# The last context normalised in halves, and the last down products unit by unit for both batches, in an attention and feed-forward kernel

### What does this kernel compute?

```
q = x^T Wq^T                      # per batch, 256 positions, 8 heads of 16
p = softmax(masked(q q^T / 4))    # 256 x 256 for each head
c = (p q) Wo^T                    # "context", then projected out
h = relu(sign(up) c * up_scale)   # 1024 hidden
y = sign(down) h * down_scale * output_scale
out = x + y
```

### Which lines change?

The context of the last batch is turned, inverted and multiplied in two halves of four heads, the first as soon as the first half's products are there; the products of the second half wait for the turn of the first, which reads the same bank. The down products of the last pair go unit by unit, both batches in each unit, each batch into its own bank as before. All four hid_lo of the last pair are formed on VectorE, each right after its hid_hi; GpSimd forms none of them.

```diff
--- before.py
+++ after.py
@@ -181,6 +181,7 @@
         context_turned, inverted, normalised = sem("context_turned"), sem("inverted"), sem("normalised")
         context_done, o_lo_done = sem("context_done"), sem("o_lo_done")
         scaled, last_hi_done, last_lo_done = sem("scaled"), sem("last_hi_done"), sem("last_lo_done")
+        last_turned, last_inverted, last_normalised = sem("last_turned"), sem("last_inverted"), sem("last_normalised")
         last_scaled, last_summed, last_stored = sem("last_scaled"), sem("last_summed"), sem("last_stored")
 
         block = ctx.enter_context(nc.Block())
@@ -189,7 +190,6 @@
 
         last_up = [ps_up, ps_ctx, ps_max[0], ps_max[1]]
         last_down = ps_exp
-        on_gpsimd = (1,)
 
         def pipeline(engine, first, slot, last):
 
@@ -448,9 +448,6 @@
 
             def last():
                 residual(B // 2 - 2)
-                for u in on_gpsimd:
-                    pool.wait_ge(last_hi_done, u + 1)
-                    hid_low(u)
                 pool.wait_ge(out_stored, 16 * (B // 2 - 1))
 
             pipeline(pool, first, slot, last)
@@ -715,6 +712,7 @@
                     pe.wait_ge(signs_made, 4 * b)
 
             def last():
+                pe.wait_ge(last_turned, 1)
                 attend(B - 1, (B - 1) % RING, 1)
 
                 left = [unit for k in range(2 * NH, 2 * NH + NH // 2) for unit in DOWN_AT.get(k, ())]
@@ -729,12 +727,9 @@
                 pe.wait_ge(o_lo_done, B)
                 for u in range(HU):
                     up(1, u, last_up[u])
-                for bi in range(2):
-                    for u in range(HU):
-                        if bi == 0 and u in on_gpsimd:
-                            pe.wait_ge(hid_lo_done, (B // 2 - 1) * HU + sum(v <= u for v in on_gpsimd))
-                        if bi == 0 and u not in on_gpsimd:
-                            pe.wait_ge(last_lo_done, sum(v not in on_gpsimd for v in range(u + 1)))
+                for u in range(HU):
+                    pe.wait_ge(last_lo_done, u + 1)
+                    for bi in range(2):
                         down(bi, u, last_down[bi][:, 0:T])
 
             pipeline(pe, first, slot, last)
@@ -1024,20 +1019,36 @@
                                             ALU.mult).then_inc(scale_made, 1)
                     dve.wait_ge(scale_made, 1)
 
+            def normalise_half(half):
+
+                columns, blocks = slice(half * T, (half + 1) * T), slice(half * BLOCKS // 2, (half + 1) * BLOCKS // 2)
+                turned = turned_context[:, columns].rearrange("p (n c) -> p n c", c=32)
+                dve.wait_ge(attended, (B - 1) * 2 + half + 1)
+                nc.vector.transpose(turned_context[:, columns], ps_ctx[:, columns]).then_inc(last_turned, 1)
+                dve.wait_ge(last_turned, half + 1)
+                nc.vector.reciprocal(inverse_sums[:, blocks], turned[:, :, DK]).then_inc(last_inverted, 1)
+                dve.wait_ge(last_inverted, half + 1)
+                inverse = inverse_sums[:, blocks].rearrange("p (n a) -> p n a", a=1)
+                nc.vector.tensor_tensor(
+                    normal_context[:, :].rearrange("p (n g c) -> p g n c", g=2, c=DK)[:, half, :, :],
+                    turned[:, :, 0:DK], inverse.broadcast_to([P, BLOCKS // 2, DK]),
+                    ALU.mult).then_inc(last_normalised, 1)
+
             def last():
                 pair = B // 2 - 1
-                for step in range(4):
-                    normalise(B - 1, step)
+                for half in range(2):
+                    normalise_half(half)
+                dve.wait_ge(last_normalised, 2)
+                nc.vector.transpose(context[:, :], normal_context[:, :]).then_inc(context_done, 1)
                 o_low(B - 1, 1, 1)
                 scale_out(pair - 1)
                 for u in range(HU):
                     tiles = slice(2 * u, 2 * u + 2)
                     dve.wait_ge(relu_done, pair * HT + (2 * u + 2))
                     nc.vector.tensor_copy(hid_hi[:, tiles, :], hidden[:, tiles, :]).then_inc(last_hi_done, 1)
-                    if u not in on_gpsimd:
-                        dve.wait_ge(last_hi_done, u + 1)
-                        nc.vector.tensor_tensor(hid_lo[:, tiles, :], hidden[:, tiles, :], hid_hi[:, tiles, :],
-                                                ALU.subtract).then_inc(last_lo_done, 1)
+                    dve.wait_ge(last_hi_done, u + 1)
+                    nc.vector.tensor_tensor(hid_lo[:, tiles, :], hidden[:, tiles, :], hid_hi[:, tiles, :],
+                                            ALU.subtract).then_inc(last_lo_done, 1)
                 for b in (B - 2, B - 1):
 
                     dve.wait_ge(down_done, b + 1)
```

### What did one profiled run look like?

One profiled execution on the slowest core, in us unless ns is written; L12 is line 12 of the kernel. 1 busy time (PEld: TensorE's weight loads), 2 busy tenths in 40 slices (PEclk: granted clock), 3 DMA queues, 4 the chain that ended last, 5 costly groups with the idle time before them and its releaser, 6 DMA issues.

```text
span 220.0 us, 5739 instructions
## 1 busy us (share of the span) xinstructions
PE 203.7 (93%) x1814; PEld 154.2 (70%) x1814; DVE 157.0 (71%) x340; ACT 141.8 (64%) x327; POOL 75.8 (34%) x100
## 2 busy tenths in 40 slices
PE   7989977978999999998999999969999999999874
PEld 3545644746888788876887788857887888676764
DVE  6790596896676977696769877965769776941483
ACT  4233516977894699477956995657846994697140
POOL 3771020003440564046502750253405640344140
PEclk9976978999999999999999999988999999999999
DMA  5369889367253535384526462571436352000011
GB/s 144 117 168 293 203 275 220 98 200 197 54 136 99 155 114 146 97 217 124 145 84 145 131 146 84 159 190 39 107 92 172 99 144 84 23 29 0 0 51 48
DMA packets 26264, 27.66 MB, mean 126 GB/s; under 512 B 3142, under 2 KB 22378, under 8 KB 26250
## 3 DMA queue, kind: packets, MB, share of 16 engines
q1 hardware_dynamic: 24906, 24.71, 42.5%
q0 software_dynamic: 880, 2.50, 3.6%
q10 hardware_dynamic: 464, 0.28, 0.5%
HBM read 17.90 MB, written 9.46 MB: 124 GB/s over the span
## 4 chain that ended last, share of the span: by engine, by line
PE 68%; SPq 9%; DMA 8%; DVE 6%; ACT 5%; issue 4%; POOL 0%; ACTq 0%; DVEq 0%; POOLq 0%
PE ps_exp L537 11%; PE ps_down L586 10%; PE ps_ctx L560 10%; PE ps_max L524 8%; PE ps_up L576 6%; PE ps_down L576 5%; DMA stack<-neg_max_rows 5%; DMA up_raw<-in_up_t 4%; PE ps_turn L477 3%; PE ps_turn L568 3%; PE ps_max L596 2%; PE ps_up L464 2%; SPq L221 2%; ACT probs L772 2%; DVE maxima L887 2%
## 5 line engine op out<-in xcount | busy, mean ns | idle before, releaser
L887 DVE TENSOR_REDUCE maxima<-ps_max 128x2 f32<-128x512 f32 x124 | 83.4, 682 | 31.2 <-PE ps_max L524 29.8
L772 ACT ACTIVATE probs<-ps_exp 128x512 f32<-128x512 f32 x124 | 73.9, 600 | 29.4 <-PE ps_exp L537 25.1
L537 PE MATMUL ps_exp<-stack 99*128 99x256 bf16 (+1 forms) x240 | 47.4, 279 | 5.6 <-DMA stack<-neg_max_rows 3.0
L418 POOL TENSOR_TENSOR hid_lo<-hidden,hid_hi 128x512 fp32r<-128x512 f32 x29 | 37.1, 1279 | 34.6 <-ACT hid_hi L787 34.1
L524 PE MATMUL ps_max<-stack 97*128 97x256 bf16 x240 | 46.4, 276 | 1.0 <-DVE maxima L887 1.0
L560 PE MATMUL ps_ctx<-probs,v_ones 128*32 128x256 f32 x512 | 35.3, 393 | 0.3 <-issue 0.2
L586 PE MATMUL ps_down<-down_sign,hid_hi 128*128 128x256 f32 x112 | 30.9, 307 | 0.0
L537 PEld LDWEIGHTS ps_exp<-stack 99*128 99x128 bf16 (+1 forms) x240 | 16.0, 99 | 20.7 <-issue 14.7
L425 POOL TENSOR_TENSOR out_all<-out_all,x_all (+1 forms) x7 | 8.9, 1271 | 59.1 <-DVE out_all L937 59.1
L586 PE MATMUL ps_down<-down_sign,hid_lo 128*128 128x256 f32 x112 | 28.1, 281 | 0.0
L524 PEld LDWEIGHTS ps_max<-stack 97*128 97x128 bf16 x240 | 23.0, 99 | 6.0 <-DVE maxima L887 2.4
(11 more groups left out here) (129 smaller groups left out, 337.9 us busy)
## 6 DMA issues: line engine op xcount, KB each, us to landing
stack<-parts_dram SPq DMA_DIRECT2D x15, 384.0 KB
stack<-parts_dram SPq DMA_DIRECT2D x45, 128.0 KB
parts_dram<-q_parts SPq DMA_DIRECT2D x15, 192.0 KB, 2.2
parts_dram<-q_parts SPq DMA_DIRECT2D x15, 128.0 KB, 1.9
parts_dram<-q_parts SPq DMA_DIRECT2D x30, 64.0 KB, 1.9
out<-out_all POOLq DMA_DIRECT2D x7, 256.0 KB, 2.6
x_all<-in_x SPq DMA_DIRECT2D x5, 256.0 KB, 2.8
up_raw<-in_up_t SPq DMA_DIRECT2D x2, 512.0 KB, 7.0
```

What stands on the lines that cost most here:

```text
L418: nc.gpsimd.tensor_tensor(hid_lo[:, 2 * u:2 * u + 2, :], hidden[:, 2 * u:2 * u + 2, :], hid_hi[:, 2 * u:2 * u + 2, :], ALU.subtract).then_ ...
L537: mm = nc.tensor.matmul(ps_exp[h % 2][:, t * T:(t + 1) * T], stack[r][0:rows, KEY, h, t * P:(t + 1) * P], stack[r][0:rows, QUERY, h, :], s ...
L772: nc.scalar.activation(probs[:, h, :], bank[:, :], ACT.Exp, scale=SCALE).then_inc(exp_done, 1)
L887: nc.vector.reduce_max(maxima[:, h // HALF, h % HALF, :], bank[:, :].rearrange("p (t k) -> p t k", t=TT), AX_X).then_inc(maxed, 1)
```

### What were the times without the change?

| | before |
|---|---|
| time, median of 3 runs (lowest to highest) | 222.8 us (221.08 to 226.0) |
| time of the profiled execution | 221.73 us |
| its span in the profile | 220.0 us |
| TensorE, products, busy | 203.7 us (93%) |
| VectorE busy | 157.0 us (71%) |
| ScalarE busy | 141.8 us (64%) |
| GpSimd busy | 75.8 us (34%) |
| mean granted clock of TensorE, as a share of full speed | 0.969 |
| share of TensorE in the chain of work that ended last | 68% |

### What did the forecast say?

At the kernel's end nothing overlaps, so one chain from last context to store sets the time. 0.45 + 0.55 + 1.6 - 0.25 - 0.35 = 2.0 us gain, giving 220.7 us, 218.8 to 222.5 us 8 times in 10.

### Did it help?

The edit saved 1.0% of the run time.

| | before | after |
|---|---|---|
| median of 22 runs (lowest to highest) | 220.77 us (218.49 to 226.0) | 218.06 us (216.39 to 221.07) |
| time of the profiled execution | 221.73 us | 220.53 us |
| its span in the profile | 220.0 us | 218.8 us |
| TensorE, products, busy | 203.7 us | 201.9 us |
| VectorE busy | 157.0 us | 157.0 us |

The ratio of the times is 0.990 with a 95% interval of 0.9868 to 0.9932; it leaves out the executions, of either kernel, that lay over 1.5% above the fastest of their kernel. The kernel became about 1% faster: 0.01 x 220.77 = 2.2 us, with the interval 1.5 to 2.9 us. The 22 runs of before include the three that were known ahead of the change, whose median was 222.8 us. The two medians lie 2.7 us apart, which is inside that interval.

The account below looks back on a forecast made before the run.

Parts of the forecast that it names:

- First half of the context early: Last batch's context on VectorE: first half's turning, inverting and multiplying move into 1.75 us of idle time, saving 0.45 us.
- the new wait of the second half's products: Last context on TensorE: second half's products wait for the first turn, which fits the idle time; no delay expected.
- Cast freed of GpSimd: Last hidden tile's splitting: VectorE takes one subtraction, about 0.6 us, loses 0.88 us of slow cast; last hid_lo 0.55 us earlier.
- The way to the other side: Slow cast not GpSimd's doing: three casts at 1.30 us, not 0.42 us; time near 223.4 us; no separate chance given.
- 8 products in place of 20 after the last hid_lo: Last down products on TensorE, unit by unit: 8 remain, 1.06 us against 2.66 us, so 1.6 us less.
- TensorE becomes the limit: Last down products: about 0.25 us of the 1.6 us gain goes because TensorE itself is then the limit.
- Scaling and adding in a queue: After the last down products: both batches' operations queue at 0.42 us each, first batch leads by 0.53 us; 0.35 us given back.

### Why was the prediction wrong in its time and right in its difference?

The time came out lower than forecast mainly because the time of the kernel before, from which the gain was taken off, was 2.0 us too high; the gain itself was forecast well. The kernel became faster because its end became shorter, from 17.11 to 15.15 us, and the largest part of that, 1.08 us, is the order of the last down products. Three pieces add almost exactly. I measured each by itself, in one profiled execution each, in kernels that changed this part alone, as the time from the start of the last score products to the end of the last addition (the drain):

| only this changed | that time | less than before |
|---|---|---|
| the down products unit by unit for both batches | 16.03 us | 1.08 us |
| all four hid_lo on VectorE | 16.56 us | 0.55 us |
| the last context in halves | 16.75 us | 0.36 us |
| sum of the three | | 1.99 us |
| the whole change | 15.15 us | 1.96 us |

Point by point:

- *First half of the context early, 0.45 us forecast.* The chain from turn to turn shrank by exactly that, from 1.95 to 1.50 us in the changed kernel. That the new wait of the second half's products would cost nothing was not quite right: these products of the second half ended about 0.05 us later, counted from the last score products, in all three kernels with the extra wait on TensorE (2.44 us after their start, against 2.38 to 2.39 us in the three kernels without it), although the turn it waits for had ended at 202.55 us and the products began at 202.87 us. With the halves alone the drain shrank by 0.36 us.
- *Cast freed of GpSimd, last hid_lo 0.55 us earlier.* Right: with the subtraction moved to VectorE alone the drain shrank by 0.55 us, and with a useless subtraction put back on GpSimd the cast took 1.52 us (0.42 us without it, 1.30 us in the kernel before) and the drain grew by 0.97 us. The way to the other side (a slow cast that was not GpSimd's doing) is refuted by it.
- *8 products in place of 20 after the last hid_lo, 1.6 us at 0.133 us a product, less 0.25 us because TensorE becomes the limit.* The net is right, 1.34 us against 1.35 us, but by two misses that cancel. From the end of the last hid_lo to the start of the last product there were 216.67 - 214.24 = 2.43 us before and 215.15 - 214.06 = 1.09 us after, 1.34 us less. Both parts were too large: with the useless subtraction put back on GpSimd the last hid_lo came so late that TensorE was ready for it, and the same stretch took 214.75 - 213.76 = 0.99 us, so the shorter row gives 1.44 us and TensorE's limit takes 0.10 us. The products start 0.12 us apart; 0.133 us came from the row's whole length, which holds the last product's own run too.
- *Scaling and adding in a queue, 0.35 us given back.* Right: from the start of the last product to the end of the last addition 1.19 us before, 1.53 us after, 0.34 us more.

The sum, 2.0 us, stands against 1.96 us in the trace and 2.2 us (1.5 to 2.9 us) by the ratio of the times, 0.990. What failed is the step that made a time of it, the base: 222.8 - 2.0 us, which is 220.8 us (the forecast has 220.7 us), with a range down to 218.8 us, against 218.06 us measured. The base was the median of three runs that themselves lay 4.9 us apart (221.08 to 226.0 us), and I took it as known; the range, 3.7 us wide, was narrower than that. Over 22 runs the same kernel has a median of 220.77 us, and 222.8 us is the third highest of them; the 19 later runs alone have 220.29 us. From the base of 220.77 us the same sum gives 218.8 us. So of the 2.7 us between 220.8 and 218.06 us the base accounts for 2.0 us. The other 0.7 us is what the two medians show beyond the sum; it lies inside the interval of the gain, and no run tells it from the spread. Why the first three runs were slower than the later ones, no run shows.

The traces show where the executions differ: ahead of the change. In six profiled executions, of the kernel before, the changed one, the three with one part each and the one with the useless subtraction, the last score products began at 200.75, 201.53, 198.83, 198.28, 199.60 and 200.14 us. All that code is common to the six, and the spread of 3.25 us exceeds the whole effect. The drain behind it came out within 0.03 us of what I had forecast for the three kernels with one part alone; these forecasts were made from the traces of the kernel before and of the changed one, so they test that the parts add.

### What carries over to other kernels?

Where one wait stands between a producer and a long row of products, order the products so that those which need the last piece are as few as possible: here the order alone was worth 1.08 of 1.96 us, with no instruction saved. In a drain, work moved off a busy engine to an idle one may hold the busy one back; look at the duration of the operation beside it, not only at whether its engine is free. When an effect is smaller than the spread between executions, forecast the difference from the stretch that changes, and give the base its own share of the range, as wide as the runs that it comes from.

### What did the runs show of the hardware?

**VectorE and GpSimd hold each other.** In the four kernels with a subtraction on GpSimd at the end, the cast on VectorE ended 0.28 to 0.29 us after GpSimd's operation beside it: in the kernel before 212.45 against 212.17 us, in the changed kernel with a useless subtraction put on GpSimd 211.97 against 211.69 us. There it also went the other way: GpSimd, released while VectorE was subtracting two tiles (209.84 to 210.53 us), took 1.79 us in place of 1.27 us.

The same hold stands at two more places of all six kernels, the changed one included. In the last slot VectorE's multiplication of the context by its inverted sums took 1.17 to 1.18 us in place of 0.42 to 0.43 us and ended 0.27 to 0.28 us after GpSimd's subtraction; in the changed kernel:

```profile
196.80 1.29 POOL L418 TENSOR_TENSOR hid_lo<-hidden,hid_hi 128x512 fp32r<-128x512 f32 x1 [0.43 <-ACT hid_hi L782]
```

```profile
197.19 1.18 DVE L916 TENSOR_TENSOR normal_context<-turned_context,inverse_sums 128x256 f32<-128x256 f32 x1
```

And the cast of unit 0 took 0.52 us in place of 0.42 us and ended 0.29 to 0.30 us after GpSimd's addition of x for the pair before (in the changed kernel 210.14 against 209.85 us). Neither row stands in the chain of the changed kernel, so there the two did not set the time.

The Trainium skill, page "SBUF — State Buffer", section "Who interferes with whom", says that the two engines share a pair of ports, that whoever issues first has it for the whole instruction, that a VectorE instruction with two inputs in this memory contends with a GpSimd instruction that reads it, and that one with at most one input there contends only in a mode that uses both pairs of ports. The trace agrees for instructions with two inputs, in both directions: the 1.18 us of VectorE's multiplication and the 1.79 us of GpSimd's subtraction. The cast has one input, and no row names its mode, so its 1.30 and 1.52 us show the hold but not the page's condition for it.

**One transfer's wait, two costs.** Around 146 us TensorE waited once for the row of maxima (`stack<-neg_max_rows`). In the kernel before (TensorE's timeline):

```profile
146.35 0.39 PE L537 MATMUL ps_exp<-stack 99*128 99x256 bf16 x2 [1.70 <-DMA stack<-neg_max_rows]
```

In the changed kernel, at the same place:

```profile
148.67 0.39 PE L534 MATMUL ps_exp<-stack 99*128 99x256 bf16 x2 [1.41 <-DMA stack<-neg_max_rows]
```

The waits differ by 0.29 us, and the granted clock of TensorE behind them differs too. Busy time by stretch of the kernel before (the column PEclk is the granted clock as a share of full speed):

```profile
145.00:146.00 1.00, 0.00 (x0) 0.00 (x0) 0.95 (x2) 0.53 (x2) 0.75 (x2) 1.00 1.00 323
146.00:147.00 1.00, 0.65 (x6) 0.54 (x7) 0.00 (x0) 0.14 (x1) 0.00 (x0) 0.92 1.04 309
147.00:148.00 1.00, 1.00 (x6) 1.00 (x6) 0.69 (x1) 0.96 (x2) 0.00 (x0) 0.50 0.20 56
...
149.00:150.00 1.00, 1.00 (x12) 0.40 (x14) 0.41 (x1) 1.00 (x4) 0.30 (x1) 0.50 0.00 0
150.00:151.00 1.00, 1.00 (x18) 0.43 (x11) 0.28 (x1) 0.67 (x3) 0.25 (x1) 0.87 0.00 0
```

And of the changed kernel:

```profile
147.00:148.00 1.00, 0.26 (x3) 0.05 (x1) 0.97 (x2) 0.70 (x2) 1.00 (x4) 1.00 0.91 271
148.00:149.00 1.00, 0.33 (x3) 0.23 (x4) 0.56 (x2) 0.14 (x1) 0.36 (x2) 1.00 1.08 340
149.00:150.00 1.00, 1.00 (x11) 0.99 (x8) 0.68 (x1) 0.82 (x2) 0.00 (x0) 1.00 0.63 186
```

After the idle 1.70 us the clock stood at 0.50, the level of 1.2 GHz, until about 150 us; after 1.41 us it stayed at 1.00, 2.4 GHz. At this place of the program it also fell in the kernel with the useless subtraction, after 1.58 us, and stayed after 0.71, 0.84 and 1.37 us in the kernels with one part each. The length of the wait alone does not settle it: in the changed kernel's execution TensorE had waited longer at another place (its timeline),

```profile
50.17 0.39 PE L534 MATMUL ps_exp<-stack 99*128 99x256 bf16 x2 [2.73 <-DMA stack<-neg_max_rows]
```

and the clock stood at 1.00 in every microsecond from 46 to 63 us. What decides it stays open.

From the exponential that began at 143.56 us to the one at 157.52 us the kernel before took 13.96 us; between the same two the changed one took 158.30 - 146.17 = 12.13 us, 1.83 us less. This is one of the places at which equal code differs between executions. Another lies between 40 and 62 us, where TensorE waited 4.4 us for the same rows in the changed kernel's execution; in all, between 30 and 160 us, it waited 6.6 us for them there and 3.0 us in that of the kernel before. Why the transfers land sooner or later was not tried.
